# A graph attention kernel without seeds in its accumulators, and a general path for rows without neighbours

**Profiler page.** One profiled execution on the slowest core, in us unless ns is written; L12 is line 12 of the kernel. 1 busy time (PEld: TensorE's weight loads), 2 busy tenths in 40 slices (PEclk: granted clock), 3 DMA queues, 4 the chain that ended last, 5 costly groups with the idle time before them and its releaser, 6 DMA issues.

```text
span 251.6 us, 5169 instructions
## 1 busy us (share of the span) xinstructions
PE 224.5 (89%) x1714; PEld 208.5 (83%) x1714; DVE 207.0 (82%) x517; ACT 164.2 (65%) x266; POOL 141.3 (56%) x188
## 2 busy tenths in 40 slices
PE   7775489899879999899989999899999999999960
PEld 7663279898769999799979898889999999999950
DVE  3657797976998899988998899889978989779681
ACT  2888974777785886697686768687687755181000
POOL 3899499126767649466756666666556373402400
PEclk9999569999999999999999999999999999999996
DMA  6999999999989969976999789986996563200212
GB/s 185 402 336 259 244 365 265 302 239 254 217 109 297 151 179 261 225 239 194 241 268 270 196 134 267 249 163 209 218 235 212 204 146 64 85 3 0 84 34 59
DMA packets 60813, 50.71 MB, mean 202 GB/s; under 512 B 36208, under 2 KB 52592, under 8 KB 60784
## 3 DMA queue, kind: packets, MB, share of 16 engines
q1 hardware_dynamic: 60784, 50.35, 81.7%
HBM read 37.75 MB, written 4.19 MB: 167 GB/s over the span
## 4 chain that ended last, share of the span: by engine, by line
PE 65%; DVE 18%; ACT 7%; issue 6%; POOL 1%; DMA 1%; ACTq 0%
PE acc L594 37%; PE scores L557 14%; PE left L573 9%; DVE e_sb L855 4%; DVE pm L891 4%; PE acc L588 3%; DVE odd L902 3%; DVE pm L896 2%; ACT below L730 2%; DVE stats L835 2%; PE turn L531 2%; DMA x_sb<-in_x 1%; ACT h_sb L708 1%; DVE mv L840 1%; ACT hT_hi L714 1%
## 5 line engine op out<-in xcount | busy, mean ns | idle before, releaser
L594 PE MATMUL acc<-h_sb,pm 128*128 128x129 f32 x1024 | 125.2, 276 | 1.6 <-DVE pm L896 1.3
L594 PEld LDWEIGHTS acc<-h_sb,pm 128*128 128x128 f32 x1024 | 119.5, 192 | 4.1 <-issue 4.0
L730 ACT ACTIVATE below<-scores 128x512 f32<-128x512 f32 x68 | 40.5, 597 | 46.0 <-PE scores L557 44.3
L405 POOL TENSOR_SCALAR w<-adj_sb 128x1024 int8<-128x1024 uint32 x44 | 47.4, 1083 | 36.4 <-DVE pm L891 33.0
L855 DVE CUSTOM_DVE_ANT_0 e_sb<-scores,below 128x512 f32<-128x512 f32 x68 | 46.6, 686 | 21.6 <-ACT below L730 21.4
L891 DVE TENSOR_TENSOR pm<-w_t,e_sb 128x1024 f32<-128x1024 int8 (+3 forms) x64 | 59.8, 936 | 1.9 <-ACT e_sb L735 1.7
L735 ACT ACTIVATE e_sb<-e_sb,neg_shift 128x1024 f32<-128x1024 f32 (+1 forms) x40 | 42.0, 1057 | 9.9 <-DVE neg_shift L873 9.9
L557 PE MATMUL scores<-hT_lo,haT_hi 128*128 128x512 f32 (+3 forms) x90 | 36.3, 404 | 6.3 <-ACT haT_lo L722 5.5
L896 DVE TENSOR_TENSOR pm<-w_t,left 128x128 f32<-128x128 int8 (+6 forms) x56 | 38.1, 681 | 2.7 <-PE left L573 2.5
L573 PE MATMUL left<-ident,e_sb 128*128 128x128 f32 x224 | 34.3, 275 | 5.8 <-DVE pm L896 5.7
L573 PEld LDWEIGHTS left<-ident,e_sb 128*128 128x128 f32 x224 | 26.2, 141 | 12.4 <-issue 10.1
(11 more groups left out here) (84 smaller groups left out, 226.6 us busy)
## 6 DMA issues: line engine op xcount, KB each, us to landing
adj_sb<-in_adj SPq DMA_DIRECT2D x32, 1024.0 KB, 6.2
x_sb<-in_x SPq DMA_DIRECT2D x7, 512.0 KB, 5.5
out<-o_sb SPq DMA_DIRECT2D x7, 512.0 KB, 3.8
w_t<-w SPq DMA_TRANSPOSE x64, 5.6
x_sb<-in_x SPq DMA_DIRECT2D x2, 256.0 KB, 3.1
out<-o_sb SPq DMA_DIRECT2D x2, 192.0 KB, 2.1
out<-o_sb SPq DMA_DIRECT2D x1, 128.0 KB, 1.8
a_col<-in_L_gnn_a SPq DMA_DIRECT2D x4, 0.5 KB, 5.8
```

The costliest lines, as they stand in the source:

```text
L405: eng.tensor_scalar(codes_of, adj_of, 1.0, 0.0, ALU.mult, ALU.add).then_inc(packed, 1)
L594: return eng.matmul(acc_block(i), pm[:, n % PS, i * P:(i + 1) * P], h_sb[:, n // T % HS, n % T, 0:D + 1], start=False, stop=(n % T == T - ...
L730: nc.scalar.activation(below[:, i % RS], score_bank(i), ACT.Relu, scale=SLOPE - 1.0).then_inc(below_ready, 1)
```

**Timings so far.**

| | us |
|---|---|
| median of 3 runs (254.06 to 255.65) | 254.43 |
| the profiled execution's own time | 253.75 |
| its span | 251.6 |
| PE matmul busy in the span | 224.5 (89%) |
| DVE busy | 207.0 (82%) |
| ACT busy | 164.2 (65%) |
| POOL busy | 141.3 (56%) |
| mean granted TensorE clock, share of full speed | 0.972 |

**Reference program.**

```python
def _L0_gnn_ref(hidden, adj, a0, a1, a2, a3):          # hidden: 8 x 1024 x 128
    def edge_score(a):
        s = jnp.einsum('bid,bjd->bij', hidden * a, hidden)
        return jax.nn.leaky_relu(s, LEAKY_SLOPE)       # 0.2
    e0, e1, e2, e3 = (edge_score(a0), edge_score(a1), edge_score(a2), edge_score(a3))
    alpha = jnp.where(adj == 1, e0, NEG_INF)           # -9e15
    alpha = jnp.where(adj == 2, e1, alpha)
    ...
    alpha = jax.nn.softmax(alpha, axis=-1)
    return jnp.matmul(alpha, hidden)
h = jnp.maximum(_layernorm(x, axis=-1), 0.0)
x = x + _L0_gnn_ref(h, adj, L0_gnn_a0, L0_gnn_a1, L0_gnn_a2, L0_gnn_a3)
```

```python
x = -0.0002422 + 1 * jax.random.normal(jax.random.fold_in(_gk, 1), (8, 1024, 128), jnp.float32)
_a = jax.random.bernoulli(jax.random.fold_in(_gk, 2), 0.00195312, (8, 1024, 1024))
adj = _a.astype(jnp.int32)
```

**Patch.** The seed goes, and with it the sums of `h` on GpSimd. The first product into a bank in each batch clears it (`start`), after a wait until the bank is evicted. VectorE raises every sum to at least half of `LEAST_SUM` ahead of the reciprocal, and the flag is now set by any inverse above `1 / LEAST_SUM`. Before, an inverse above `0.5 / (SEED * N)`, which only the seed leaves, did not set it.

```diff
-                def add_seed(b):
-                    eng.wait_ge(rounded, 2 * b + 2)
-                    for k, tiles in enumerate(BANKS):
...
-                        for part, sums in enumerate((hs_lo, hs_hi)):
-                            ins = eng.matmul(acc[:, k, 0:n * W], tiny[:, :], sums[:, :].unsqueeze(1).to_broadcast([P, n, W]),
-                                             start=(part == 0), stop=False, skip_group_check=True)
-                    ins.then_inc(seeded, 1)
+                def await_bank(n, i):
+                    if n % T == 0 and i % PER_BANK == 0:
+                        b = n // T
                         if b:
-                            eng.wait_ge(evicted, 3 * (b - 1) + k + 1)
+                            eng.wait_ge(evicted, len(BANKS) * (b - 1) + i // PER_BANK + 1)
...
                 def add_block(n, i):
+                    await_bank(n, i)
                     return eng.matmul(acc_block(i), pm[:, n % PS, i * P:(i + 1) * P], h_sb[:, n // T % HS, n % T, 0:D + 1],
-                                      start=False, stop=(n % T == T - 1), skip_group_check=True)
+                                      start=(n % T == 0 and i % PER_BANK == 0), stop=(n % T == T - 1), skip_group_check=True)
...
                 def invert(b):
                     eng.wait_ge(evicted, 3 * b + 3)
-                    eng.reciprocal(inv[:, b], agg_sb[:, :, D]).then_inc(inv_ready, 1)
+                    eng.tensor_scalar(sums[:, :], agg_sb[:, :, D], LEAST_SUM / 2, None, ALU.max).then_inc(sums_ready, 1)
+                    eng.wait_ge(sums_ready, b + 1)
+                    eng.reciprocal(inv[:, b], sums[:, :]).then_inc(inv_ready, 1)
...
                 def decide_sums():
                     eng.wait_ge(inv_ready, B + 2)
-                    eng.tensor_scalar(in_doubt[:, :, :], inv[:, :, :], 0.5 / (SEED * N), None, ALU.is_gt).then_inc(doubts, 1)
+                    eng.tensor_reduce(most[:, :], inv[:, :, :].rearrange("p b t -> p (b t)"), AX_X, ALU.max).then_inc(doubts, 1)
                     eng.wait_ge(doubts, 1)
-                    eng.scalar_tensor_tensor(in_doubt[:, :, :], inv[:, :, :], 1.0 / LEAST_SUM, in_doubt[:, :, :],
-                                             op0=ALU.is_gt, op1=ALU.subtract).then_inc(doubts, 1)
-                    eng.wait_ge(doubts, 2)
-                    eng.tensor_reduce(lanes[:, 2:3], in_doubt[:, :, :].rearrange("p b t -> p (b t)"), AX_X,
-                                      ALU.max).then_inc(lanes_ready, 1)
+                    eng.tensor_scalar(lanes[:, 2:3], most[:, :], 1.0 / LEAST_SUM, None, ALU.is_gt).then_inc(lanes_ready, 1)
```

More of the change, by code:

```diff
@@ L28 @@
 LEAST_PER_A = SLOPE * 128.0
-SEED = 2.0 ** -106
 LEAST_SUM = 2.0 ** -71
@@ L116, in build @@
         ident = sb("ident", [P, P])
-        tiny = sb("tiny", [P, P], F32R)
         neg_half = sb("neg_half", [P, T])
@@ L153, in build @@
         pm = sb("pm", [P, PS, N])
[L154 to L157, removed]
         agg_sb = sb("agg_sb", [P, T, W])
         inv = sb("inv", [P, B, T])
-        in_doubt = sb("in_doubt", [P, B, T])
+        sums = sb("sums", [P, T])
+        most = sb("most", [P, 1])
         o_sb = sb("o_sb", [P, T, D])
@@ L225, in build @@
         evicted = sem("evicted")
[L226 to L229, removed]
+        sums_ready = sem("sums_ready")
         inv_ready = sem("inv_ready")
@@ L420, in norm_factors @@
                     eng.tensor_tensor(shift[:, at, cols], neg_mean[:, cols], rstd[:, at, cols], ALU.mult).then_inc(shift_sem, 1)
[L422 to L443, removed]
                 def scale(b, half):
@@ L465, in _ @@
                 eng.memset(h_sb[:, :, :, D:D + 1], 1.0).then_inc(zeroed, 1)
-                eng.memset(tiny[:, :].bitcast(F32), SEED).then_inc(zeroed, 1)
-                eng.memset(hs1[:, D + 1:W], 0.0).then_inc(zeroed, 1)
                 for half in range(2):
@@ L478, in _ @@
                     pack(g)
-                halve_rows(0)
-                sum_rows(0)
-                round_sum(0)
                 pack(T)
@@ L507, in _ @@
                         norm_factors(c + 2, 0, mv_ready, moments_ready, rstd_ready, shift_ready)
[L508 to L512, removed]
                 eng.wait_ge(flag_ready, 1)
@@ L575, in turn_left @@
                     ins.then_inc(left_ready, 1)
-                def add_seed(b):
-                    eng.wait_ge(rounded, 2 * b + 2)
-                    for k, tiles in enumerate(BANKS):
+                def await_bank(n, i):
+                    if n % T == 0 and i % PER_BANK == 0:
+                        b = n // T
                         if b:
-                            eng.wait_ge(evicted, 3 * (b - 1) + k + 1)
-                        else:
-                            eng.wait_ge(lo_ready, 4)
+                            eng.wait_ge(evicted, len(BANKS) * (b - 1) + i // PER_BANK + 1)
+                        elif i == 0:
+                            eng.wait_ge(split, 4)
                             eng.wait_ge(leaky_ready, PIECES)
-                        n = len(tiles)
-                        for part, sums in enumerate((hs_lo, hs_hi)):
-                            ins = eng.matmul(acc[:, k, 0:n * W], tiny[:, :], sums[:, :].unsqueeze(1).to_broadcast([P, n, W]),
-                                             start=(part == 0), stop=False, skip_group_check=True)
-                    ins.then_inc(seeded, 1)
                 def add_block(n, i):
+                    await_bank(n, i)
                     return eng.matmul(acc_block(i), pm[:, n % PS, i * P:(i + 1) * P], h_sb[:, n // T % HS, n % T, 0:D + 1],
-                                      start=False, stop=(n % T == T - 1), skip_group_check=True)
+                                      start=(n % T == 0 and i % PER_BANK == 0), stop=(n % T == T - 1), skip_group_check=True)
                 def await_products(n):
@@ L626, in _ @@
                     eng.matmul(acc[:, 0, 0:P], ident[:, :], ident[:, :], start=True, stop=True)
-                eng.wait_ge(zeroed, 6)
+                eng.wait_ge(zeroed, 4)
                 for i in range(PIECES):
@@ L646, in _ @@
                     if n is not None:
-                        if n % T == 0:
-                            add_seed(n // T)
                         if n < G - 2:
@@ L917, in finish_last @@
                             eng.wait_ge(agg_done, G - 1)
-                        eng.reciprocal(inv[:, b, lo:lo + n], acc_rows(k, n)[:, :, D]).then_inc(inv_ready, 1)
+                        eng.tensor_scalar(sums[:, lo:lo + n], acc_rows(k, n)[:, :, D], LEAST_SUM / 2, None,
+                                          ALU.max).then_inc(sums_ready, 1)
+                        eng.wait_ge(sums_ready, b + k + 1)
+                        eng.reciprocal(inv[:, b, lo:lo + n], sums[:, lo:lo + n]).then_inc(inv_ready, 1)
                         eng.wait_ge(inv_ready, b + k + 1)
```

**Outcome.** The changed kernel takes 2384.89 us (median of 4 runs, 2375.84 to 2392.05) against 255.04 us before (254.06 to 256.20): 9.35 times as long, interval 9.29 to 9.40. The forecast was 2,240 us, range 1,850 to 2,650.

The account below looks back on a forecast made before the run. TensorE bounds the middle of the kernel before; after the change empty rows add the general path, a serial chain over 64 tiles. 247 us first pass + 1,860 us tiles + 136 us batch heads: about 2,240 us, range 1,850 to 2,650 us.

Parts of the forecast that it names:

- The main cause: Flag rule: about 13.5% of rows, some 1,100 of 8,192, are empty and send every engine into the general path.
- The first pass: Before the general path: removing the seed products, 7.5 us of the chain, gives at most about 7 us, ending about 247 us.
- The tile: One of 64 row tiles in the general path, a serial chain: 24.5 us at full clock, 32 us at half.
- the choice of 29 us: General path: 29 us taken per tile, between 24.5 and 32 us; 64 tiles make 1,860 us.
- its granted clock falls where it idles: TensorE in the general path, busy a third of the time: at half clock its matmuls add 7.5 us a tile.
- the four products with their copies: In each tile: six matmuls, 1.4 us, then a predicated copy; about 3.0 us with handovers, 12 us for four.
- Minimum, leaky step and exponential: In each tile after the products: minimum and leaky step 2.7 us, exponential 1.14 us.
- transposes, copies and aggregation: End of each tile: eight transposes, two copies and eight matmuls of 0.09 us each, 3.4 us together.
- 18 more handovers: In each tile: some 18 further handovers between engines, guessed at 0.1 us each.
- the part around the turned row: Start of each tile, before the products: the turned row and eight small operations of up to 0.48 us, 3.5 us.
- The head of a batch: General path, start of each batch: loading, statistics and normalising, not overlapped, about 17 us, 136 us in eight.
- The way to the other side: No row is empty, the flag stays zero and only the seeds' removal counts: 247 us; faster by over 1%: 0.01.

**Why the prediction was right.**

**The main cause.** The loss is the general path, and rows without edges call it. The changed kernel differs from a fast one only in a rule: with the same changed kernel, but with the limit on the inverses of the sums four times as high, so that an empty row no longer sets the flag, the time was 248.5 us; with the kernel before, seeds and all, but with the rule that an empty row sets the flag, it was 2397.5 us against 2384.9 of the change. So 2,138 of the 2,384 us of the span are a second computation of all eight batches, after a first one that took the usual time. The prediction found this in the inputs, not in the trace: an edge probability of 1 in 512 over 1024 places leaves, by its count, more than a row in ten empty, and one such row in 8,192 is enough. How many rows are empty no run counted; the runs show that the flag is set.

**The first pass.** The forecast was that the seeds' removal gives at most about 7 us, with the general path starting after 247 us. In the changed kernel with the higher limit it gave 5.5 us (253.97 to 248.52; by the interval of the ratio 1.4 to 6.8 us), and the general path's first load was issued at 245.9 us. This was right.

**The tile.** The forecast priced a tile as a chain without overlap, 24.5 us at full clock and 32 us at half, and took 29 us between them. Both ends held as sums. At half clock a tile was 31.95 us; with added matmuls that held the granted clock at 0.95, another was 24.7 us. That it is a chain was shown by letting TensorE run one product ahead of VectorE's copies: a product then cost 2.36 us and not 4.59, and the launch 2,024 us. The step that was off is the choice of 29 us, near the middle: the mean tile, from a batch's first turned row to the end of its last aggregation, was 31.1 us, which in 64 tiles is 134 of the 145 us that the forecast lacked. TensorE spends most of the general path at its lower level, and the granted clock of whole batches was 0.58 to 0.62. The step "its granted clock falls where it idles" was right, and its share was undersized.

Single products of one tile show both levels side by side, in the chain of waits of the changed kernel, where the granted clock is 0.50 in the first and 1.00 in the second:

```profile
269.29 2.91 PE left L637 x6
...
273.88 1.65 PE scores L637 x6
```

The same six matmuls take 2.91 us and, 4.6 us later, 1.65 us. What TensorE did in between is 2.9 us of matmuls and a 1.7 us wait for a copy. Of the general path's 256 products 58 were this short: no first product of a tile, but 42 of the 64 fourth ones. After four products TensorE waits 5.9 us for the last copy, the minimum, the leaky step and the exponential, and the transposes that follow run at half clock in every tile (1.96 us, against 1.08 us where matmuls fill that wait).

The Trainium skill, page "TensorE: Matmul & The Clock Gate", section "What's actually happening", says that the clock has two levels, 1.2 and 2.4 GHz, and that the throttled one is the default, which activity lifts. The trace agrees: 512-column matmuls start 0.43 us apart or 0.23 us, and the granted clock of a kernel whose TensorE is filled with useless matmuls rises from 0.63 to 0.96.

**Inside the tile** errors cancelled, so that the two ends came out as close as they did is in part luck. In the tile of 24.7 us with the clock held up, the four products with their copies took 13.4 us where 12 was forecast: six matmuls lasted 1.64 us and not six times the 0.23 us between starts. Minimum, leaky step and exponential took 4.2 us (3.8 forecast), and transposes, copies and aggregation 4.0 us (3.4 forecast). The aggregation was priced as eight matmuls of 0.09 us; in the trace it is sixteen, two for each product in fp32, 2.02 us at full clock and 3.75 us at half; against that, one of the two copies runs beside the transposes. What made up for these are the 1.8 us guessed for 18 more handovers, which the stretches measured here already hold, and the part around the turned row, 3.1 us where 3.5 was forecast.

**The head of a batch.** Loading, statistics and normalising were forecast at 17 us, 136 us in eight; from the end of a batch's last aggregation to the next batch's first turned row there were 18.3 us (1041.52 to 1059.79 us), 146 us in eight. Of these, the load of 512 KB alone was 5.0 us. This step held. Sum of the measured terms: 246 + 64 x 31.1 + 8 x 18.3 = 2,383 us, where the span is 2,383.9 us.

**The way to the other side**, that no row is empty and only the seeds count, was forecast at 247 us and held for nearly impossible. Its price is what the kernel with the higher limit showed, 248.5 us; its condition did not hold.

**What to carry to other kernels.**

Before a guard is tightened, count from the inputs how often it fires: a fallback that the traces never show can weigh far more than all that a change saves (here 5.5 us saved and 2,138 us paid). A path that has never run can still be priced from rows, as a chain of its operations with the nearest shapes; price TensorE's part at both clocks, and where its matmuls come in bursts between other engines' work, as here, lean to the lower one (31.1 us a tile, between 24.7 and 31.95). Filler that is to hold the clock has to be sized to the idle time in the trace, for too much of it becomes the chain.

**What the runs showed that was not expected.**

- More than doubling the number of TensorE's matmuls made the launch shorter: 12,034 in 1996.1 us against 4,866 in 2384.9 us, with VectorE's and ScalarE's instructions unchanged.
- With 17,538 matmuls the clock was as high (0.964) and the time nearly that of no filler (2370.1 us): fillers longer than the waits that they fill cost all that the clock gave.
- Letting TensorE run a product ahead gave 361 us, close to the 389 us of the fillers, with the mean clock still at 0.706: VectorE then set the pace, at 2.36 us a product. Whether the two gains add up was not tried.
